# GpSimd's order around vc_lo, four banks for y, and the first residual added by TensorE

**Trace summary.** How to read it: one execution, slowest core, us unless ns; L and a number is a source line. 1 busy time by engine, 2 the same in 40 slices (tenths; PEclk the granted TensorE clock), 3 DMA queues, 4 the chain that set the end, 5 groups by cost and what they waited for, 6 DMA issues and landing times.

```text
span 174.6 us, 3048 instructions; the slowest of 8 cores (172.3 to 174.6 us)
## 1 busy us (share of the span) xinstructions
PE 160.8 (92%) x997; PEld 139.0 (80%) x999; DVE 143.4 (82%) x320; ACT 123.2 (71%) x328; POOL 140.4 (80%) x151
## 2 busy tenths in 40 slices
PE   5799989881999999989999999999999999999992
PEld 1449969760999898969998899889988998997891
DVE  3493689979269986999999999999999996788741
ACT  2082679786358886868888788878987785786540
POOL 6770365799979999999999999999999999994050
PEclk9999999999579999999999999999999999999999
DMA  3999889999968064629997328232003300330001
GB/s 39 263 288 308 189 236 331 334 302 314 336 192 302 5 203 141 247 35 309 304 282 290 133 109 267 97 130 111 4 2 101 139 6 0 96 145 0 4 0 60
DMA packets 12133, 29.03 MB, mean 166 GB/s; under 512 B 852, under 2 KB 4694, under 8 KB 11094
## 3 DMA queue, kind: packets, MB, share of 16 engines
q1 hardware_dynamic: 10176, 22.02, 39.2%
q0 software_dynamic: 1936, 6.82, 12.8%
q10 hardware_dynamic: 6, 0.00, 0.0%
HBM read 27.53 MB, written 1.31 MB: 165 GB/s over the span
## 4 chain that ended last, share of the span: by engine, by line
PE 43%; DVE 25%; POOL 20%; issue 5%; ACT 3%; DMA 2%; ACTq 0%; DVEq 0%; POOLq 0%
POOL probs L420 6%; DVE probs L866 4%; DVE w_lo L848 4%; DVE pT_lo L878 4%; PE ps_late L1184 4%; PE ps_early L1103 3%; PE ps_late L1186 3%; PE ps_late L1185 3%; DVE kT_lo L947 3%; POOL rstd L445 3%; PE ps_scores L1168 3%; POOL roped L438 2%; PE ps_early L1222 2%; POOL kt_raw L402 2%; POOL w_lo L409 2%
## 5 line engine op out<-in xcount | busy, mean ns | idle before, releaser
L420 POOL TENSOR_SCALAR probs<-probs,row_inv 128x640 f32<-128x640 f32 x32 | 39.0, 1221 | 1.7 <-DVE row_inv L874 1.6
L592 ACT ACTIVATE probs<-probs,lowest 128x640 f32<-128x640 f32 x32 | 26.6, 832 | 7.3 <-DVE lowest L866 7.3
L414 POOL TENSOR_TENSOR wo_lo<-wo_raw,wo_hi 128x512 fp32r<-128x512 f32 x16 | 20.7, 1299 | 9.4 <-ACT wo_hi L587 9.4
L866 DVE CUSTOM_DVE_ANT_0 probs<-ps_scores,mask,rstd 128x640 f32<-128x640 f32 x28 | 24.5, 876 | 4.1 <-PE ps_scores L1168 3.1
L1184 PE MATMUL ps_late<-w_lo,yT_hi 128*128 128x256 f32 x88 | 26.0, 295 | 0.5 <-POOL w_lo L409 0.4
L1185 PE MATMUL ps_late<-w_hi,yT_hi 128*128 128x256 f32 x88 | 25.4, 289 | 0.0
L1186 PE MATMUL ps_late<-w_hi,yT_lo 128*128 128x256 f32 x88 | 25.4, 288 | 0.0
L587 ACT ACTIVATE wo_hi<-wo_raw 128x512 fp32r<-128x512 f32 x32 | 19.0, 632 | 2.8 <-PE ps_out L1293 2.8
L569 ACT ACTIVATE w_hi<-w_raw 128x512 fp32r<-128x512 f32 (+1 forms) x36 | 18.6, 582 | 0.0
L1184 PEld LDWEIGHTS ps_late<-w_lo,yT_hi 128*128 128x128 f32 x88 | 17.3, 197 | 1.4 <-POOL w_lo L409 0.6
L878 DVE TENSOR_TENSOR pT_lo<-ps_early,pT_hi 128x512 fp32r<-128x512 f32 x22 | 15.1, 688 | 3.8 <-ACT pT_hi L600 3.4
(11 more groups left out here) (178 smaller groups left out, 477.1 us busy)
## 6 DMA issues: line engine op xcount, KB each, us to landing
wo_raw<-out_w_t SPq DMA_DIRECT2D x8, 1024.0 KB, 8.7
w_raw<-qkv_w_t SPq DMA_DIRECT2D x7, 1024.0 KB, 9.4
w_raw<-qkv_w_t SPq DMA_DIRECT2D x7, 512.0 KB, 7.1
w_raw<-qkv_w_t POOLq DMA_DIRECT2D x3, 512.0 KB, 6.2
kt_turned<-kt_raw SPq DMA_DIRECT2D x1, 1024.0 KB, 5.3
probs<-x_t SPq DMA_DIRECT2D x1, 256.0 KB, 4.2
out<-out_sb SPq DMA_DIRECT2D x2, 128.0 KB, 1.9
kv_raw<-kv_cache,kv_at POOLq DMA_INDIRECT x8, 6.4
```

What stands on the lines that cost most here:

```text
L414: pool.tensor_tensor(wo_lo[:, h, :], wo_raw[:, g % 2, h, :], wo_hi[:, h, :].bitcast(F32), ALU.subtract).then_inc(wo_lo_pool, 1)
L420: pool.tensor_scalar(row, row, row_inv[:, n % 2, h:h + 1], 1.0, ALU.mult, ALU.mult).then_inc(normed, 1)
L592: act.activation(row, row, ACT.Exp, bias=lowest[:, n % 2, h:h + 1], scale=-1.0, accum_out=row_sum[:, n % 2, h:h + 1]).then_inc(exp_done, 1)
L866: dve.tensor_tensor_reduce(probs[:, s, h, :].rearrange("p (j k) -> p j k", j=2), score_banks(n, h)[:, :, 0:KHALF], mask[:, :].rearrange("p ...
```

**Timings so far.**

| | before |
|---|---|
| median of 3 runs | 176.23 us |
| the profiled execution, its time | 176.35 us |
| its span, slowest core (all cores) | 174.6 us (172.3 to 174.6) |
| TensorE matmuls busy | 160.8 us (92%) |
| VectorE busy | 143.4 us (82%) |
| GpSimd busy | 140.4 us (80%) |
| ScalarE busy | 123.2 us (71%) |
| the chain that ended last, by engine | PE 43%, DVE 25%, POOL 20%, issue 5%, ACT 3% |

**Reference program.**

```
y = x + einsum('bij,bkj->bik', x, weight[adapter_id])     # 128 x 512 for each sequence
q, k, v = y @ Wq.T, y @ Wk.T, y @ Wv.T                    # 32 query heads, 8 key/value groups of 128
q, k = rope(rmsnorm(q)), rope(rmsnorm(k))
keys, values = [512 cached rows, gathered by page] + [128 new rows]
p = softmax(where(valid, q @ keys.T / sqrt(128), -1e30))  # 128 x 640 for each head
out = y + (p @ values) @ Wo.T
```

**Modification.** The reciprocals of the first queries' root mean squares are taken after the second half of their rotation is summed. In step 0 GpSimd normalises the last two heads ahead of `cached_v_low`, in later steps the third head, and in steps 1 to 6 VectorE inverts the sum of the fourth head between the low parts of the cached and of the new keys. y is made in four blocks of 128 columns in four banks, with a copy and a subtraction for each. The copy of y, its turning back and `out_sb`'s early fill are gone; in step 1 eight matmuls add yT_hi and yT_lo, against an identity of type fp32r, to the bank of the output, and the last instruction is a copy.

```diff
@@ GpSimd, first_scores
-                cached_v_low(0)
                 normalise(0, 2)
                 normalise(0, 3)
+                cached_v_low(0)
@@ GpSimd, step
-                if nxt:
+                if nxt and m > 0:
                     inverse_rms_q(m)
                 if cur:
+                    normalise(n, 2)
                     cached_v_low(n)
-                    normalise(n, 2)
                     normalise(n, 3)
                 if m == 0:
                     rope_sum_q(0, 1)
+                    inverse_rms_q(0)
@@ ScalarE
-            def keep_y():
-                act.wait_ge(y_turned, 1)
-                act.wait_ge(tables_done, 2)
-                act.activation(out_sb[:, :], ps_scores[:, 0, :], ACT.Copy).then_inc(y_kept, 1)
-            def copy_y():
...
-            for i in range(2):
-                act.wait_ge(l0_done, i + 1)
-                half = yT_hi[:, i * HC // 2:(i + 1) * HC // 2, :].rearrange("p c s -> p (c s)")
-                act.activation(half, ps_l0[i][:, 0:Y_HALF], ACT.Copy).then_inc(yT_hi_done, 1)
+            for c in range(HC):
+                act.wait_ge(l0_done, c + 1)
+                act.activation(yT_hi[:, c, :], ps_l0[c], ACT.Copy).then_inc(yT_hi_done, 1)
@@ VectorE
+                dve.tensor_copy(ident_r[:, :], ident[:, :]).then_inc(ident_r_made, 1)
...
-                dve.wait_ge(y_kept, 1)
                 dve.wait_ge(out_done, GROUPS)
...
-                    dve.tensor_tensor(out_sb[:, half], ps_out[:, half], out_sb[:, half], ALU.add).then_inc(out_ready, 1)
+                    dve.tensor_copy(out_sb[:, half], ps_out[:, half]).then_inc(out_ready, 1)
@@ VectorE, step
                 if nxt and m > 0:
-                    keys_low(m)
+                    cached_keys_low(m)
+                if cur:
+                    invert(n, 3)
+                if nxt and m > 0:
+                    new_keys_low(m)
                     for i in range(len(q_banks(m))):
                         queries_low(m, i)
-                if cur:
-                    invert(n, 3)
@@ TensorE
-                if n == 0 and h == 0:
-                    pe.wait_ge(y_kept, 1)
-                elif n in (0, LAST) and h > 0:
+                if n in (0, LAST) and (n == 0 or h > 0):
...
-            def turn_y():
...
+            def add_y():
+                pe.wait_ge(ident_r_made, 1)
+                pe.wait_ge(qT_lo_done, q_turns(2))
+                for part in (yT_hi, yT_lo):
+                    for c in range(HC):
+                        pe.matmul(ps_out[:, c * P:(c + 1) * P], part[:, c, :], ident_r[:, :],
+                                  start=(part is yT_hi and c == 0), stop=False)
...
                 if nxt:
                     project_kv(m)
+                if n == 1:
+                    add_y()
                 if prev:
                     turn_probs(p, 0)
```

More of the change, by code:

```diff
@@ L155, in wq_pool_before @@
             return wq_before(g) - wq_dve_before(g)
-        yT = sb("yT", [P, HC, SEQ])
         yT_hi = sb("yT_hi", [P, HC, SEQ], F32R)
@@ L201, in adapter_paged_attention @@
         ident = sb("ident", [P, P])
+        ident_r = sb("ident_r", [P, P], F32R)
         angle, turns, rest, sin_t, cos_t = (sb(name, [P, HALF]) for name in ("angle", "turns", "rest", "sin_t", "cos_t"))
@@ L234, in adapter_paged_attention @@
         ps_kn = ps_kv[:, KVW:KVW + SEQ]
-        ps_l0 = (ps_scores[:, 0, :], ps_scores[:, 1, :])
+        ps_l0 = [bank_y[:, 0:SEQ] for bank_y in (ps_scores[:, 0, :], ps_scores[:, 1, :], ps_turn[1], ps_turn[0])]
         ps_rows = ps_q[:, 0:HALF + 2 * DIM]
@@ L265, in adapter_paged_attention @@
         l0_done = sem("l0_done")
-        yT_done = sem("yT_done")
-        y_turned = sem("y_turned")
-        y_kept = sem("y_kept")
+        ident_r_made = sem("ident_r_made")
         yT_hi_done = sem("yT_hi_done")
@@ L613, in square_k @@
                 act.activation(vn_hi[:, m % VN_SLOTS, :], ps_kv[:, DIM:KVW], ACT.Copy).then_inc(vn_hi_done, 1)
-            def keep_y():
-                act.wait_ge(y_turned, 1)
-                act.wait_ge(tables_done, 2)
-                act.activation(out_sb[:, :], ps_scores[:, 0, :], ACT.Copy).then_inc(y_kept, 1)
-            def copy_y():
-                for i in range(2):
-                    act.wait_ge(yT_lo_done, i + 1)
-                    half = yT[:, i * HC // 2:(i + 1) * HC // 2, :].rearrange("p c s -> p (c s)")
-                    act.activation(half, ps_l0[i][:, 0:Y_HALF], ACT.Copy).then_inc(yT_done, 1)
             def keys_high(m):
@@ L748, in step @@
                     exponent(n, 2)
-                if m == 0:
-                    copy_y()
                 if nxt:
@@ L770, in step @@
                     wkv_high(1, 0)
-                    keep_y()
                     queries_high(0, 1)
@@ L933, in _ @@
                 wq_low(0, i)
[L934 to L938, removed]
+            for c in range(HC):
+                dve.wait_ge(yT_hi_done, c + 1)
+                dve.tensor_tensor(yT_lo[:, c, :], ps_l0[c], yT_hi[:, c, :].bitcast(F32), ALU.subtract
                                   ).then_inc(yT_lo_done, 1)
@@ L941, in _, with cached_keys_low @@
                 wq_low(0, i)
-            def keys_low(m):
+            def cached_keys_low(m):
                 dve.wait_ge(kcT_hi_done, m + 1)
@@ L947, in keys_low, with new_keys_low @@
                 dve.tensor_tensor(low, whole, high.bitcast(F32), ALU.subtract).then_inc(kcT_lo_done, 1)
+            def new_keys_low(m):
                 dve.wait_ge(knT_hi_done, m + 1)
@@ L973, in first_scores @@
                 invert(0, 2)
-                keys_low(1)
+                cached_keys_low(1)
+                new_keys_low(1)
                 queries_low(1, 0)
@@ L988, in first_rotations @@
                 rope_q(0, 1)
-                keys_low(0)
+                cached_keys_low(0)
+                new_keys_low(0)
                 queries_low(0, 0)
@@ L1113, in _ @@
             pe.wait_ge(pool_made, POOL_MADE)
-            for i in range(2):
-                x_half = xT[:, i * HC // 2:(i + 1) * HC // 2, :].rearrange("p c s -> p (c s)")
-                pe.matmul(ps_l0[i][:, 0:Y_HALF], ident[:, :], x_half, start=True, stop=False)
+            for c in range(HC):
+                pe.matmul(ps_l0[c], ident[:, :], xT[:, c, :], start=True, stop=False)
             warm_up(WARM_AFTER_X, ps_pv)
@@ L1120, in _ @@
                 for o in range(HC):
-                    i, j = divmod(o, HC // 2)
                     for c in range(part * CPA, (part + 1) * CPA):
-                        last = pe.matmul(ps_l0[i][:, j * SEQ:(j + 1) * SEQ], adapter_w[:, c, o * P:(o + 1) * P], xT[:, c, :],
-                                         start=False, stop=(c == HC - 1 and j == HC // 2 - 1))
-                    if part == ADAPTER_PARTS - 1 and j == HC // 2 - 1:
+                        last = pe.matmul(ps_l0[o], adapter_w[:, c, o * P:(o + 1) * P], xT[:, c, :],
+                                         start=False, stop=(c == HC - 1))
+                    if part == ADAPTER_PARTS - 1:
                         last.then_inc(l0_done, 1)
@@ L1193, in wait_for_chunk @@
                         pe.wait_ge(wkv_lo_done, WKV_PIECES * m + c // CPP + 1)
-                        if m == 0:
-                            pe.wait_ge(yT_lo_done, c // CPP + 1)
+                    if m == 0:
+                        pe.wait_ge(yT_lo_done, c + 1)
                 project(ps_kv[:, 0:KVW], slice(QW, QW + KVW), kv_done, wait_for_chunk)
@@ L1288, in project_out @@
                         pe.wait_ge(wo_lo_pool, WO_POOL * p + h - WO_DVE + 1)
-                    pe.matmul(ps_out[:, :], oT_hi[:, h, :], wo_lo[:, h, :], start=(p == 0 and h == 0), stop=False)
+                    pe.matmul(ps_out[:, :], oT_hi[:, h, :], wo_lo[:, h, :], start=False, stop=False)
                     pe.matmul(ps_out[:, :], oT_hi[:, h, :], wo_hi[:, h, :], start=False, stop=False)
@@ L1394, in step @@
                 if m == 0:
-                    turn_y()
                     warm_up(WARM_BEFORE_SCORES[0], ps_pv)
@@ L1409 @@
 KT_AHEAD = 5
-Y_HALF = HC // 2 * SEQ
 WKV_PIECES = 2
```

**After the run.** The edit saved 1.3% of the run time.

The changed kernel takes 173.53 us, median of 9 runs (173.26 to 174.97); the kernel before, beside it, 176.19 us (10 runs). The ratio is 0.9872, with a 95% interval of 0.9838 to 0.9907: 1.3% faster, some 2.3 us, and so within 2%. The prediction was 174.8 us in a range of 173.2 to 176.2.

A forecast was written before the change was run, and what follows sets the result against it. TensorE was taken as nearly gapless from 44 us, held up before by the first rotations and above all GpSimd in step 1; 0.58 + 0.2 + 0.8 - 0.3 + 0.1, about 1.4 us, gave 174.8 us, range 173.2 to 176.2.

The forecast's parts named there:

- The first rotations: In the start, TensorE's wait for the rotated queries: 0.58 us gained by turning the order, another 0.2 from y.
- The first term: In the start, summing the rotated queries' second half ahead of the reciprocal root gives 0.58 us.
- The second: In the start, leaving out y's turning, two copies and their wait, with y in four blocks, gives another 0.2 us.
- Step 1: vc_lo's 1.27 us leave TensorE's 4.14 us wait for the fourth normalised head; 0.8 us of it counts as gain.
- its reason: In step 1 GpSimd, full until 70 us, can use the advance only as far as it stood idle, 0.76 us.
- Later steps: vc_lo's order gives nothing; the earlier reciprocal delays low parts by about 0.07 us, 0.3 us lost in four steps.
- The end: At the last instruction, a copy in place of an addition gives perhaps 0.1 us.
- The rival way: GpSimd gives back all the advance; VectorE waits for the fourth exponential, 0.3 us in each of six steps: 177.3 us.
- The way to more: TensorE keeps all 1.27 us in step 1 and the start gives over 1 us: 173.5 us.

**Why the prediction was right, and where it was wrong.**

The prediction was 174.8 us, a gain of 1.4; the gain is 2.3 us by the ratio of 0.9872 (0.9838 to 0.9907). The range held and the direction was right, but one of its steps had the wrong sign, one named the wrong engine, and a loss in step 0 was not foreseen. These errors partly cancelled, and the range was 3 us wide, so it is in part luck that it held.

**The main cause.** The new order of GpSimd and VectorE gives most of the time. It takes a reciprocal and vc_lo out of TensorE's waits, and it changes which GpSimd operation runs beside which of VectorE's, and so how long both last. With the order changed alone the kernel had a ratio of 0.9903 to the one before, 1.7 us; with y's new way alone 0.997 over all executions and 0.994 over those in which neither die was slowed, 0.5 to 1.1 us. Counted between the first `shift` of scores on VectorE in one step and in the next, the order's part falls in three places: 0.48 us in the start (from the adapter's matmuls to the first step), about 0.5 in steps 1 and 2 (more where the clock did not fall, see below), and 0.69 in steps 3 to 5.

**The first rotations: 0.58 us for the order, 0.2 for y.** The first term was right: it measured 0.48. The second was too small: y's four blocks, and the turning and two copies left out, gave 0.55 us. Of the two together, 1.03 us, step 0 gave 0.38 back, for which the prediction had no term. In the profiled core of the changed kernel ScalarE waits there 2.07 us for a load of weights, and step 0 lasts 13.33 us, against 11.74 in two other cores. That the load takes back the advance is read from this core and was not tested.

**Step 1: the 1.27 us of vc_lo leave TensorE's wait of 4.14, and 0.8 us reach the end.** What moved was more than vc_lo. TensorE turned the first probabilities 2.29 us behind the beginning of step 1 in place of 4.79, in all eight cores, since the two normalisations now run mostly beside VectorE operations that read PSUM and take 1.56 us in all, in place of 3.52 beside VectorE's run of weight subtractions. From the timeline of before:

```profile
40.28 3.52 POOL L420 TENSOR_SCALAR probs<-probs,row_inv 128x640 f32<-128x640 f32 x2
```

What reached the end was less: steps 1 and 2 are 0.52 us shorter. With vc_lo put back ahead of the normalisations of step 0 they are 0.4 us longer, with VectorE's early reciprocal of the fourth head put back 0.8 us. So this term, 0.8 us, measured about half, and its reason failed: GpSimd did use its idle 0.76 us, but what held TensorE up in its place was VectorE. VectorE, full from 39 to 56 us, now meets GpSimd at work. In the changed kernel, VectorE from 39 to 54 us:

```profile
39.68 3.23 DVE L825 TENSOR_TENSOR w_lo<-w_raw,w_hi 128x512 fp32r<-128x512 f32 x3
42.83 2.29 DVE L836 TENSOR_TENSOR wo_lo<-wo_raw,wo_hi 128x512 fp32r<-128x512 f32 x1
49.95 2.20 DVE L836 TENSOR_TENSOR wo_lo<-wo_raw,wo_hi 128x512 fp32r<-128x512 f32 x1
52.07 1.73 DVE L831 TENSOR_TENSOR w_lo<-w_raw,w_hi 128x512 fp32r<-128x512 f32 x1
```

The same operations before the change:

```profile
40.22 2.40 DVE L842 TENSOR_TENSOR w_lo<-w_raw,w_hi 128x512 fp32r<-128x512 f32 x3
42.54 0.68 DVE L853 TENSOR_TENSOR wo_lo<-wo_raw,wo_hi 128x512 fp32r<-128x512 f32 x1
53.43 0.94 DVE L853 TENSOR_TENSOR wo_lo<-wo_raw,wo_hi 128x512 fp32r<-128x512 f32 x1
54.30 0.68 DVE L848 TENSOR_TENSOR w_lo<-w_raw,w_hi 128x512 fp32r<-128x512 f32 x1
```

That is 9.45 us for what took 4.70. TensorE then waits 2.05 us for pT_lo, the low part of the turned probabilities, and behind this wait the granted clock fell to 0.5 (1.2 GHz) for 3.4 us in all eight cores. Where it did not fall, in two cores of the run with the order alone, with the same wait, steps 1 and 2 took 40.6 us against 41.7 in a core where it did; with one of these VectorE operations moved behind the outputs it fell in no core, and they took 40.5. So this fall costs 1.1 to 1.3 us. It is not new, though: in the kernel before, the clock fell around the end of the wait of 4.14 us, for 6.8 us in six cores, of which 4.6 to 6.0 lay behind the wait, and for 3.4 us in two. The window of its profiled core (columns: window, its length, busy us and instructions of each engine, granted TensorE clock, share of the DMA engines, GB/s):

```profile
43.00:50.00 7.00, 6.14 (x27) 6.14 (x28) 2.67 (x7) 1.71 (x3) 6.44 (x8) 0.51 0.73 261
```

The change moved the fall from one wait to the next, so its 1.1 to 1.3 us are what the changed kernel still pays, and not a loss against the kernel before.

That VectorE's longer operations lose the rest of the advance is argued from rows, as no run took this contention away alone. But two cores of the kernel before speak for it. They are the two whose clock stood at 0.5 for only 3.4 us, so that TensorE got ahead there too. In one of them, VectorE:

```profile
51.32 2.15 DVE L853 TENSOR_TENSOR wo_lo<-wo_raw,wo_hi 128x512 fp32r<-128x512 f32 x1
53.40 1.53 DVE L848 TENSOR_TENSOR w_lo<-w_raw,w_hi 128x512 fp32r<-128x512 f32 x1
```

TensorE waits 1.7 us for pT_lo there, and steps 1 and 2 took 42.9 us in both, longer than the 41.9 to 42.4 of the six others.

**Later steps: 0.3 us lost by the early reciprocal, nothing from vc_lo.** This is the step that failed: steps 3 to 5 gained 0.69 us. The prediction looked for waits of TensorE for normalised heads, found none, and put the order of vc_lo at nothing there. But what GpSimd runs beside VectorE's kT_lo (the low part of the cached keys) sets how long that lasts, 1.64 us beside vc_lo and 1.16 beside a normalisation, and before the change kT_lo lay on the chain to the next step's scores. With GpSimd's order of these steps put back alone, kT_lo was at 1.64 us again, and with the reciprocal still early the weight subtractions of both engines fell together: steps 4 and 5 took 18.76 us in place of 17.45, and the kernel 1.0047 of the time of before. With the reciprocal put back alone they stayed at 17.45. So in steps 4 and 5 the early reciprocal costs nothing where GpSimd's order is new, and 1.1 us a step (18.76 against 17.68) where it is old. In step 2 it gave 0.8 us.

**The end: a copy in place of an addition, 0.1 us.** Behind step 6 the means differ by 0.05 us.

**The rival way**, GpSimd giving back the advance and VectorE losing 0.3 us in each of six steps, 177.3 us, did not come about. (With the other terms as they stand its losses add up to 177.1.) A kernel with the reciprocal early and GpSimd's order of before in steps 1 to 6 did end above the kernel before, but because the weight subtractions of both engines met.

**The way to more**, in which TensorE keeps all of the 1.27 us and the start gives over 1 us, was put at 173.5 us, and the kernel took 173.53. That is luck. The start did give 1.03 us, but steps 1 and 2 gave 0.5 and not 1.27, and the rest came from steps 3 to 5, which this way left out; with the other terms as they stand its two gains make 174.1.

**What to carry to other kernels.**

Where VectorE and GpSimd both subtract or scale SBUF data, read their rows side by side before pricing a change of order: an operation of 0.7 us may last 1.2 or 2.3 us by what the other engine has just begun, so moving one operation off a wait changes the length of others. Put the short GpSimd operations, or none, beside the VectorE operation that others wait for, and long ones beside VectorE operations that read PSUM. And an advance won ahead of a full engine is not a gain yet: follow it to the next wait, and look at the granted clock behind that wait, in every core and in both kernels.

**What the runs showed of the hardware.**

- A VectorE subtraction with two SBUF inputs can lose its turn to a GpSimd operation that starts after it. VectorE's wo_lo of the changed kernel began at 42.83 us, during an indirect DMA issued by GpSimd (41.92 to 43.25), and ended at 45.12, 0.56 us after the end of a GpSimd subtraction that began only at 43.28; the one at 49.95 did the same (DMA 49.19 to 50.26, then a subtraction to 51.59, end at 52.15). The DMA is not needed for it: in a core of the kernel before, wo_lo began at 51.32, during a GpSimd subtraction (50.84 to 52.14), and ended at 53.47, 0.55 us after a normalisation that began at 52.11. In other places VectorE got the turn (kT_lo from 112.09, ahead of the vc_lo begun at 112.67). What decides it was not isolated.
- In the runs of the experiments the granted clock was also 0.81 for stretches of 3 to 16 us, in addition to 1.0 and 0.5. A step 3 that took 17.6 us at 1.0 took 20.2 where the clock was 0.81 for 15 us, and the step behind it 16.9 in place of 17.45. The Trainium skill, "TensorE: Matmul & The Clock Gate", Part 1, names such a level, 13/16, and has the whole die go to it. The measurement differs: in the run with the order alone, cores 0 to 3, 6 and 7 showed it near 80 us, and cores 4 and 5, of the same die as 6 and 7, did not; its length was the same by pairs (15.1 us in cores 0 and 1, 16.1 in 2 and 3, 7.5 in 6 and 7).
- A wait of about 2 us in TensorE was followed by the half clock in one core and not in another, at the same place of the same program (41.71 and 40.62 us for steps 1 and 2).
